# Layer feed-forward: four of the eight down products of a pair in three passes, their parts from a second gelu on ScalarE and a difference on VectorE

## The chip, the core and the metric

The kernel runs on one core of a Trainium2 chip. The metric is the device time of one execution in microseconds (us). The engines are TensorE (PE in the rows; its weight loads are PEld), VectorE (DVE), ScalarE (ACT), GpSimd (POOL) and SyncE (SP, which only starts DMAs here). Each works through its own queue in order and waits on semaphores.

## The reference

Eight sequences of 512 tokens pass through three parts that are added up along the way:

```python
h = tok(x)                       # gather, one softmax attention, feed-forward, layer norms
h = h + attn(layernorm(h))       # 4 layers, below
h = h + moe(layernorm(h))        # gate, 8 experts, top 2

for i in range(4):               # attn: 8 heads, width 128
    h = layer_norm(x) * ln1_g[i] + ln1_b[i]
    x = x + causal_linear_attn(h @ wq[i], h @ wk[i], h @ wv[i]) @ wo[i] + bo[i]
    h = layer_norm(x) * ln2_g[i] + ln2_b[i]
    x = x + gelu(h @ w1[i] + b1[i]) @ w2[i] + b2[i]      # 128 -> 512 -> 128
```

The change lies in the last line, in all four layers. Everything is float32, to a tight tolerance.

## The kernel before, in words

Sequences are worked on in pairs; slot s is 0 or 1 within a pair, and there are four pairs. Every engine has its own program, written out by hand in the order in which it runs, with semaphores between them: there is no scheduler. The stages follow one another: token attention, token feed-forward, then per layer attention (four pairs) and feed-forward (four pairs), then the mixture of experts.

The feed-forward of a pair has eight units u: units 0 to 3 are the four 128-wide blocks of the hidden layer for slot 0, units 4 to 7 those for slot 1.

- **TensorE** makes the up product of a unit (`ff_up`) in three passes over parts in a reduced float32 format (fp32r): high weights by high input, high by low, low by high. Input and weights were split before into a rounded high part and a low remainder. It writes one of four PSUM banks. The down product of a unit (two instructions on full float32, from g and w_f) adds to the bank of its slot. Up products run two units ahead (`ff_lead`). In between stand groups of four transposes: of the normalised input of the next pair (`norm_transposes`, n), and of the result (`ff_transposes`, yT), which is computed transposed.
- **ScalarE** turns each bank into g by one gelu with bias; it also scales the transposed input (`ff_affine`, hT), and adds the bias to the down sum (`ff_bias`, yT).
- **VectorE** normalises the input of the next pair (`prepare`: four TENSOR_SCALAR a slot, line 650), adds the result to x and takes its statistics (`ff_residual`), and splits hT into parts (`split_input`: a CAST, then a difference).
- **GpSimd** makes reciprocal standard deviations, and in attention the running sums over buckets (`contexts`, line 478), the bias on x (`attn_front`), and the parts of weights (`split`: a product by one, then a difference): w1 once a layer, early in attention, and a quarter of the mixture's weights (w_up, w_dn) once a layer, at the start of the feed-forward.

The first pair's units 0 and 1 are made while attention ends: TensorE issues up 0, the last attention output of slot 0, up 1, that of slot 1, then up 2 and so on. VectorE takes those two outputs into x, with statistics, before its first `prepare`. In the mixture stage half of the down products already go in three passes (hid_hi, hid_lo, w_dn_hi, w_dn_lo), with parts made on GpSimd.

Of the kernel before, what the change touches and what calls it, by code (L numbers as in the profile page):

```python
# [67 lines left out]
def build(nc, ids, emb, pos, consts, tok_w, tok_rows, attn_w, attn_bo, ffn_w, moe_up, moe_dn, moe_down, moe_c, out):  # L68
# [7 lines left out]
    with ctx:  # L76
# [3 lines left out]
        def sem(name):  # L80
            return ctx.enter_context(nc.semaphore(name))
# [117 lines left out]
        d_start = sem("d_start")  # L199
        d_la, d_bo, d_f, d_up, d_down, d_out = (sem(f"d_{k}") for k in ("la", "bo", "f", "up", "down", "out"))  # L200
        d_gather = sem2("d_gather")
        setup_pool, setup_dve = sem("setup_pool"), sem("setup_dve")
        dve_steps = {k: sem(f"dve_steps_{k}") for k in ("su", *DVE_STEPS)}
        pool_steps = {k: sem(f"pool_steps_{k}") for k in POOL_STEPS}
# [18 lines left out]
        h_aff, h_hi_ready, h_split = sem2("h_aff"), sem2("h_hi_ready"), sem2("h_split")  # L223
        w1_hi_ready, w1_split = sem("w1_hi_ready"), sem("w1_split")

# [44 lines left out]
        def _(sp):  # L270
# [13 lines left out]
            sp.dma_start(w_dn[:, :], moe_dn[:, 0:DN_COLS]).then_inc(d_up, 16)  # L284
            sp.dma_start(w_down[:, :], moe_down).then_inc(d_down, 16)
            with sp.Fori(0, LAYERS - 1) as l:
# [43 lines left out]
        def _(pool):  # L330
# [127 lines left out]
            def layer_phases(layer, first=False, last=False):  # L458
# [51 lines left out]
                pool.wait_ge(d_f, layer * 16 + 32)  # L510
                split(w1_hi[:, :], w1_lo[:, :], w_f[:, 0:FF], w1_hi_ready, layer + 2, w1_split)
                with pool.Fori(1, PAIRS) as pair:
# [115 lines left out]
        def _(dve):  # L628
# [36 lines left out]

            def prepare(pair, k):

                nxt = (pair + 1) % PAIRS
                for s in range(2):
# [15 lines left out]
            ins.then_inc(setup_dve, 1)  # L685
            dve.tensor_reduce(b2_sum[:, :], c_moe[:, E + J * E:], AX.X, ALU.add).then_inc(dve_steps["su"], 1)
            dve.wait_ge(dve_steps["su"], 1)

# [179 lines left out]
            def layer_phases(layer, first=False, last=False):  # L868
# [118 lines left out]
                stp.close()  # L987

                def ff(pair, first_pair=False, last_pair=False):
                    if not (last and last_pair):  # L990
                        prepare(pair, ff_k(pair))
                    else:
                        gate_stats(0)
                    if not first_pair:
                        ff_residual(pair - 1, 1)
                    if not last_pair:
                        ff_split(pair + 1, 0)
                    ff_residual(pair, 0)
                    if not last_pair:
                        ff_split(pair + 1, 1)  # L1000
# [66 lines left out]
        def _(act):  # L1067
# [93 lines left out]
            def feed_forward(k, f, first=False, last=None, tok=False, layer=None):  # L1161

                for u in range(2 * J):
                    act.wait_ge(z_ps, f * (2 * J) + (u + 1))
                    c = 2 * FF + 2 + u % J
                    act.activation(g[u % 4][:, :], bank(ZB[u % 4]), ACT.Gelu, bias=w_f[:, c:c + 1]).then_inc(g_ready, 1)  # L1166
                    if tok and u in TOK_INPUT:
                        s = TOK_INPUT.index(u)
                        if last is None:
                            tok_input(k + 1, s)  # L1170
                        else:
                            act.wait_ge(tok_out_ready[s], 1)
                            prepare(k, 0, s)
                    if u == 1 and not first:
                        ff_bias(f - 1, 1)
                    if u == 5:
                        next_affine(k, 0, last, layer)
                        ff_bias(f, 0)
# [120 lines left out]

            act.wait_ge(setup_dve, 2)  # L1300
            input_hi(0)
# [9 lines left out]
        def _(pe):  # L1311
# [109 lines left out]

            def feed_forward(k, f, first=False, last=None):

                for u in range(2 * J):
                    if u + ff_lead < 2 * J:
                        ff_up(f, u + ff_lead)
                    elif not last:
                        ff_up(f + 1, u + ff_lead - 2 * J)
                    s, j = divmod(u, J)
                    pe.wait_ge(g_ready, f * (2 * J) + (u + 1))  # L1430
                    ins = pe.matmul(bank(YB[s]), w_f[:, FF + j * P:FF + (j + 1) * P], g[u % 4][:, :],  # L1431
                                    start=(j == 0), stop=(j == J - 1))
                    if j == J - 1:
                        ins.then_inc(y_ps[s], 1)
# [312 lines left out]
```

## Time and profile before

| | |
|---|---|
| three runs | median 1113.99 us (1112.73 to 1118.31) |
| the profiled execution | 1117.17 us, of which the span from first to last instruction is 1115.3 us |
| TensorE busy | 1045.0 us, 94% of the span; mean granted clock 0.983 |
| VectorE, ScalarE, GpSimd busy | 801.2 us (72%), 747.5 us (67%), 691.8 us (62%) |
| chain that ended last | PE 59%, issue 13%, POOL 13%, DVE 10%, ACT 3% |
| layer feed-forwards | four, of about 60 us each, between 263 and 697 us |

A busy share is a mean over stages with different limits, so the stages have to be read apart. Matmuls are pipelined and their ends are modelled: on TensorE the distance from one start to the next says more than a duration. In the rows, `[0.42 <-DVE x_lo L664]` means that the engine had stood idle for 0.42 us until that instruction of VectorE ended.

### The profile page before, as it was taken

The page shows a single profiled execution, that of the slowest core. Times are in us where ns is not written, and L with a number is a line of the kernel's source. Part 1 is how long each engine was busy: PE and PEld are TensorE (multiplying, and loading weights), DVE is VectorE, ACT ScalarE, POOL GpSimd, SP SyncE. Part 2 cuts the span into 40 slices and gives each one's busy share as a digit, 9 for nine tenths or more (in the row PEclk, how much of TensorE's full clock was granted, in tenths as well). Part 3 has the DMA queues.
Part 4 walks back from the last instruction along what each step waited for, and adds up shares of the span by engine and source line. Part 5 has one row for each costly group of instructions (what it writes and reads, how often), then busy time and mean ns, then how long its engine had stood idle before and what let it go on. Part 6 is the DMA issues. An engine that isn't in the chain of part 4 may idle for free.

```text
span 1115.3 us, 19534 instructions
## 1 busy us (share of the span) xinstructions
PE 1045.0 (94%) x5384; PEld 754.9 (68%) x5384; DVE 801.2 (72%) x2324; ACT 747.5 (67%) x1345; POOL 691.8 (62%) x1000
## 2 busy tenths in 40 slices
PE   5999988798999899898999899899999999999998
PEld 2766655686668766786668766576766667676765
DVE  2576788777557765676557743688888888888886
ACT  3555646465566545765566555698988888898887
POOL 7733267877238652677238631486868787786956
PEclk9999989799999999999999999899999999999999
DMA  5200000000000010000000000000000000000000
GB/s 140 63 0 1 1 0 20 1 0 14 28 20 1 1 40 1 19 0 22 18 20 1 0 1 1 0 10 11 10 9 9 9 9 9 19 9 9 9 11 9
DMA packets 14029, 15.56 MB, mean 14 GB/s; under 512 B 5152, under 2 KB 10144, under 8 KB 13856
## 3 DMA queue, kind: packets, MB, share of 16 engines
q1 hardware_dynamic: 12960, 12.93, 4.1%
q0 software_dynamic: 1024, 2.10, 0.7%
q8 instruction: 20, 0.33, 0.1%
q14 instruction: 25, 0.20, 0.1%
HBM read 12.91 MB, written 2.11 MB: 13 GB/s over the span
## 4 chain that ended last, share of the span: by engine, by line
PE 59%; issue 13%; POOL 13%; DVE 10%; ACT 3%; POOLq 1%; DMA 0%; DVEq 0%; ACTq 0%
PE ps L1655 8%; PE ps L263 6%; PE ps L1431 5%; PE ps L1618 5%; PE ps L1619 4%; PE ps L1620 4%; POOL cm L478 4%; PE ps L1483 3%; PE ps L1633 2%; PE ps L1635 2%; PE ps L1634 2%; POOL rstd L340 2%; PE ps L1516 2%; PE ps L1401 2%; PE ps L1500 2%
## 5 line engine op out<-in xcount | busy, mean ns | idle before, releaser
L1288 ACT ACTIVATE ps<-ps,c_moe 128x512 f32<-128x512 f32 x256 | 168.6, 659 | 45.3 <-DVE hT L1023 44.9
L1023 DVE TENSOR_TENSOR hT<-ps,rb 128x512 f32<-128x512 f32 x256 | 174.2, 681 | 15.1 <-PE ps L1620 14.3
L1289 ACT ACTIVATE pr<-hT,c_moe 128x512 f32<-128x512 f32 x256 | 183.5, 717 | 0.0
L1431 PE MATMUL ps<-g,w_f 128*128 128x512 f32 x320 | 165.4, 598 | 0.0
L1166 ACT ACTIVATE g<-ps,w_f 128x512 f32<-128x512 f32 x160 | 108.6, 689 | 65.6 <-PE ps L1403 65.4
L1618 PE MATMUL ps<-x_hi,w_up_hi 128*128 (+1 forms) x256 | 149.5, 584 | 2.2 <-issue 1.6
L338 POOL TENSOR_TENSOR st_nmean<-st_mv,minus_t 128x4 f32<-128x4 f32 x80 | 16.1, 201 | 170.5 <-DVE st_mv L645 170.4
L478 POOL TENSOR_TENSOR cm<-cm 128x136 f32<-128x136 f32 x192 | 90.8, 473 | 49.0 <-DVE cm L888 36.5
L1401 PE MATMUL ps<-x_hi,w_hi 128*128 128x512 f32 x160 | 103.3, 646 | 8.2 <-DVE x_lo L664 8.2
L1042 DVE TENSOR_TENSOR qT<-ps,pr 128x512 f32<-128x512 f32 x128 | 88.1, 688 | 20.1 <-ACT pr L1289 18.6
L1620 PE MATMUL ps<-x_hi,w_up_lo 128*128 (+1 forms) x256 | 101.3, 396 | 0.0
L1619 PE MATMUL ps<-x_lo,w_up_hi 128*128 (+1 forms) x256 | 101.3, 396 | 0.0
L1042 DVE TENSOR_TENSOR kT<-ps,pr 128x512 f32<-128x512 f32 x128 | 87.8, 686 | 18.7 <-ACT pr L1289 18.2
L835 DVE TENSOR_TENSOR x<-ps,x 128x512 f32 (+1 forms) x64 | 44.1, 688 | 77.9 <-PE ps L263 52.7
L590 POOL TENSOR_TENSOR hid_lo<-qT,hid_hi 128x512 fp32r<-128x512 f32 x72 | 93.0, 1291 | 4.7
L587 POOL TENSOR_TENSOR hid_hi<-qT,one_t 128x512 fp32r<-128x512 f32 x56 | 58.4, 1042 | 46.5 <-DVE qT L1042 46.5
L1655 PE MATMUL ps<-kT,w_down 128*128 128x512 f32 x144 | 74.3, 597 | 1.2 <-ACT yT L1275 1.0
L590 POOL TENSOR_TENSOR hid_lo<-kT,hid_hi 128x512 fp32r<-128x512 f32 x56 | 72.5, 1295 | 2.8
L1618 PEld LDWEIGHTS ps<-x_hi,w_up_hi 128*128 128x128 f32 x256 | 48.6, 190 | 37.3 <-issue 31.7
L1124 ACT ACTIVATE hT<-ps,w_f 128x512 f32<-128x512 f32 x40 | 30.6, 777 | 63.9 <-PE ps L263 63.9
L263 PEld LDWEIGHTS ps<-con,n 128*128 128x128 f32 x352 | 43.0, 144 | 43.5 <-issue 39.7
L1619 PEld LDWEIGHTS ps<-x_lo,w_up_hi 128*128 128x128 f32 x256 | 48.8, 191 | 31.6 <-issue 26.6
(156 smaller groups left out, 2617.8 us busy)
## 6 DMA issues: line engine op xcount, KB each, us to landing
w_f<-ffn_w SPq DMA_DIRECT2D x5, 515.5 KB, 3.3
w_up<-moe_up SPq DMA_DIRECT2D x4, 512.0 KB, 3.9
out<-h_tok SPq DMA_DIRECT2D x8, 256.0 KB, 2.3
rb<-ratio_rows SPq DMA_DIRECT2D x7, 256.0 KB, 5.0
w_la<-attn_w SPq DMA_DIRECT2D x4, 257.0 KB, 2.8
w_dn<-moe_dn SPq DMA_DIRECT2D x4, 256.0 KB, 4.1
w_down<-moe_down SPq DMA_DIRECT2D x1, 1024.0 KB, 10.7
x<-emb,idx POOLq DMA_INDIRECT x32, 2.6
```

What stands on the lines that cost most here:

```text
L478: ins = pool.tensor_tensor(cm[s][:, u, 0:CW], cm[s][:, u - 1, 0:CW], cm[s][:, u, 0:CW], ALU.add)
L590: pool.tensor_tensor(hid_lo[HB[i]][:, :], src, hid_hi[HB[i]][:, :].bitcast(F32), ALU.subtract).then_inc(hid_split, 1)
L1023: dve.tensor_tensor(z2[u % 2][:, :], bank(MZB[u % 4]), rb[:, turn(b)], ALU.mult).then_inc(mz2_ready, 1)
L1042: dve.tensor_tensor(hid[u % 4][:, :], bank(MZB[u % 4]), g2[u % 2][:, :], ALU.add).then_inc(mh_ready, 1)
L1288: act.activation(bank(MZB[u % 4]), bank(MZB[u % 4]), ACT.Gelu, bias=b1)
L1289: act.activation(g2[u % 2][:, :], z2[u % 2][:, :], ACT.Gelu, bias=b1).then_inc(mg_ready, 1)
L1401: pe.matmul(dst, w1_hi[:, w], h_hi[s], start=True, stop=False)
L1431: ins = pe.matmul(bank(YB[s]), w_f[:, FF + j * P:FF + (j + 1) * P], g[u % 4][:, :], start=(j == 0), stop=(j == J - 1))
L1618: pe.matmul(dst, w_up_hi[:, w], x1_hi[:, turn(b)], start=True, stop=False)
L1619: pe.matmul(dst, w_up_hi[:, w], x1_lo[:, turn(b)], start=False, stop=False)
L1620: pe.matmul(dst, w_up_lo[:, w], x1_hi[:, turn(b)], start=False, stop=True).then_inc(mz_ps, 1)
L1655: ins = pe.matmul(bank(MYB), w_down[:, w:w + P], hid[u % 4][:, :], start=(u == 0), stop=(u == E * J - 1))
```

## The change

In the four layers' feed-forwards (not the token one), units 0, 1, 2 and 4 of each pair have their down product made in three passes over fp32r parts, in place of the two float32 instructions. ScalarE computes the gelu of such a unit twice: once into hid_hi, which rounds it to the high part, and once in place in the PSUM bank. VectorE subtracts the one from the other into hid_lo (`gelu_lo`). GpSimd splits three of the four blocks of w2 once a layer, right behind w1. The split products stand two units later in TensorE's order than before; slot 0 therefore closes with unit 2, and its `ff_bias` and `ff_transposes` move from u = 5 to u = 6. Two semaphores are merged into others (the one for a sum in the setup, the one for the load of w_down).

In TensorE's order, first of the last pair of a layer (names carry their buffer numbers; yT1 is the result of slot 1 of the pair before). Before:

```order
L1401 MATMUL ps<-x1_hi,w1_hi 128x512
L1402 MATMUL ps<-x1_lo,w1_hi 128x512
L1403 MATMUL ps<-x1_hi,w1_lo 128x512
L1431 MATMUL ps<-g0,w_f 128x512
L1401 MATMUL ps<-x1_hi,w1_hi 128x512
L1402 MATMUL ps<-x1_lo,w1_hi 128x512
L1403 MATMUL ps<-x1_hi,w1_lo 128x512
L1431 MATMUL ps<-g1,w_f 128x512
L263 MATMUL ps<-con,yT1 128x128 x4
```

The same place in the changed kernel:

```order
L1427 MATMUL ps<-x1_hi,w1_hi 128x512
L1428 MATMUL ps<-x1_lo,w1_hi 128x512
L1429 MATMUL ps<-x1_hi,w1_lo 128x512
L1427 MATMUL ps<-x1_hi,w1_hi 128x512
L1428 MATMUL ps<-x1_lo,w1_hi 128x512
L1429 MATMUL ps<-x1_hi,w1_lo 128x512
L271 MATMUL ps<-con,yT1 128x128 x4
L1462 MATMUL ps<-hid_hi0,w2_hi 128x512
L1463 MATMUL ps<-hid_lo0,w2_hi 128x512
L1464 MATMUL ps<-hid_hi0,w2_lo 128x512
```

The transposes of yT1 now stand behind two up products, and the down products of units 0 and 1 behind them. In ScalarE's order the bias that makes yT1 stands here in the same pair, before:

```order
L1124 ACTIVATE hT1<-ps,w_f 128x512
L1252 REGISTER_ALU
L1252 COMPARE_AND_BRANCH
L1166 ACTIVATE g0<-ps,w_f 128x512
L1166 ACTIVATE g1<-ps,w_f 128x512
L1132 ACTIVATE yT1<-ps,w_f 128x512
```

and in the changed kernel:

```order
L1188 ACTIVATE hid_hi0<-ps,w_f 128x512
L1189 ACTIVATE ps<-ps,w_f 128x512
L1188 ACTIVATE hid_hi1<-ps,w_f 128x512
L1189 ACTIVATE ps<-ps,w_f 128x512
L1152 ACTIVATE yT1<-ps,w_f 128x512
```

It kept its place behind the units 0 and 1, which are four activations now. VectorE's order at the start of a layer's feed-forward, from the statistics of the last attention output on, before:

```order
L637 BN_STATS st1<-x 128x6 x4
L631 MEMSET scratch_aggr 128x1
L645 BN_AGGR st_mv1<-st1 128x2 x4
L650 TENSOR_SCALAR n0<-x,rstd,nbias 128x128 x4
L650 TENSOR_SCALAR n1<-x,rstd,nbias 128x128 x4
L662 CAST x1_hi<-hT0 128x512
```

and in the changed kernel:

```order
L654 BN_AGGR st_mv1<-st1 128x2 x4
L1000 TENSOR_TENSOR hid_lo0<-ps,hid_hi0 128x512
L659 TENSOR_SCALAR n0<-x,rstd,nbias 128x128 x4
L1000 TENSOR_TENSOR hid_lo1<-ps,hid_hi1 128x512
L659 TENSOR_SCALAR n1<-x,rstd,nbias 128x128 x4
L1000 TENSOR_TENSOR hid_lo2<-ps,hid_hi2 128x512
L1000 TENSOR_TENSOR hid_lo0<-ps,hid_hi0 128x512
L671 CAST x1_hi<-hT0 128x512
```

The four differences (units 0, 1, 2 and 4) stand between the halves of `prepare` and the CAST. The diff, cut to its core:

```diff
+FF_SPLIT = (0, 1, 2, 4)
+FF_LAG = 2
+FF_COLS = 3 * P
+FF_ORDER = [sorted(range(s * J, (s + 1) * J), key=lambda u: u + FF_LAG - 0.5 if u in FF_SPLIT else u) for s in range(2)]
+FF_OPEN, FF_CLOSE = [o[0] for o in FF_ORDER], [o[-1] for o in FF_ORDER]
...
@@ GpSimd, attention of each layer @@
-                split(w1_hi[:, :], w1_lo[:, :], w_f[:, 0:FF], w1_hi_ready, layer + 2, w1_split)
+                split(w1_hi[:, :], w1_lo[:, :], w_f[:, 0:FF], w1_hi_ready, 2 * layer + 2, w1_split)
+                split(w2_hi[:, :], w2_lo[:, :], w_f[:, FF:FF + FF_COLS], w1_hi_ready, 2 * layer + 3, w1_split, 1)
...
@@ VectorE @@
+                def gelu_lo(pair, u):
+                    dve.wait_ge(g_ready, (layer * PAIRS + pair + PAIRS) * (2 * J) + (u + 1))
+                    dve.tensor_tensor(hid_lo[u % 4][:, :], bank(ZB[u % 4]), hid_hi[u % 4][:, :].bitcast(F32),
+                                      ALU.subtract).then_inc(g_split, 1)
+
                 def ff(pair, first_pair=False, last_pair=False):
+                    gelu_lo(pair, 0)
                     if not (last and last_pair):
-                        prepare(pair, ff_k(pair))
+                        prepare(pair, ff_k(pair), (0,))
                     else:
                         gate_stats(0)
+                    gelu_lo(pair, 1)
+                    if not (last and last_pair):
+                        prepare(pair, ff_k(pair), (1,))
+                    gelu_lo(pair, 2)
                     if not first_pair:
                         ff_residual(pair - 1, 1)
+                    gelu_lo(pair, 4)
                     if not last_pair:
                         ff_split(pair + 1, 0)
                     ff_residual(pair, 0)
...
@@ ScalarE @@
+                    if u in FF_SPLIT and not tok:
+                        act.activation(hid_hi[u % 4][:, :], z, ACT.Gelu, bias=b1)
+                        act.activation(z, z, ACT.Gelu, bias=b1).then_inc(g_ready, 1)
+                    else:
+                        act.activation(g[u % 4][:, :], z, ACT.Gelu, bias=b1).then_inc(g_ready, 1)
...
                     if u == 5:
                         next_affine(k, 0, last, layer)
+                    if u == (5 if tok else 6):
                         ff_bias(f, 0)
...
@@ TensorE @@
+            def ff_down_split(f, u, opens, closes):
+
+                s, j = divmod(u, J)
+                w = slice(j * P, (j + 1) * P)
+                pe.wait_ge(g_split, (f - PAIRS) * len(FF_SPLIT) + (FF_SPLIT.index(u) + 1))
+                pe.matmul(bank(YB[s]), w2_hi[:, w], hid_hi[u % 4][:, :], start=opens, stop=False)
+                pe.matmul(bank(YB[s]), w2_hi[:, w], hid_lo[u % 4][:, :], start=False, stop=False)
+                ins = pe.matmul(bank(YB[s]), w2_lo[:, w], hid_hi[u % 4][:, :], start=False, stop=closes)
+                if closes:
+                    ins.then_inc(y_ps[s], 1)
+
+            def feed_forward(k, f, first=False, last=None, tok=False):
 
                 for u in range(2 * J):
+                    if not tok and u - FF_LAG in FF_SPLIT:
+                        ff_down_split(f, u - FF_LAG, u - FF_LAG in FF_OPEN, u - FF_LAG in FF_CLOSE)
                     if u + ff_lead < 2 * J:
                         ff_up(f, u + ff_lead)
                     elif not last:
                         ff_up(f + 1, u + ff_lead - 2 * J)
...
+                    if tok or u not in FF_SPLIT:
+                        ff_down(f, u, u % J == 0 if tok else u in FF_OPEN, u % J == J - 1 if tok else u in FF_CLOSE)
                     if u == 1 and not first:
                         ff_transposes(f - 1, 1)
                     if u == 3 and last != "gating":
                         norm_transposes(k + 1, 0, k + 1)
-                    if u == 5:
+                    if u == (5 if tok else 6):
```

## Rows read from the trace of the kernel before

Times at the start of a row are us from the span's start, then the duration in us (of a group of instructions where the row ends in a count), the engine, the source line and the operation.

**Rows 1.** Windows of 25 us: each engine's busy time, granted clock (PEclk), DMA.

```profile
300.00:325.00 25.00, 25.00 (x112) 16.85 (x111) 12.29 (x55) 15.45 (x25) 6.50 (x16) 1.00 0.07 22
```

**Rows 2.** Timeline of TensorE, layer 0, pair 1 into pair 2.

```profile
292.23 0.60 PE L263 MATMUL ps<-con,n 128*128 128x128 f32 x4
...
293.36 1.02 PE L1431 MATMUL ps<-g,w_f 128*128 128x512 f32 x2
...
294.91 1.02 PE L1431 MATMUL ps<-g,w_f 128*128 128x512 f32 x2
...
296.46 1.02 PE L1431 MATMUL ps<-g,w_f 128*128 128x512 f32 x2
297.32 0.60 PE L263 MATMUL ps<-con,yT 128*128 128x128 f32 x4
```

**Rows 3.** Timeline of TensorE in the mixture stage, up and split down.

```profile
834.03 0.40 PE L1633 MATMUL ps<-hid_hi,w_dn_hi 128*128 128x512 f32 x1
...
835.43 0.40 PE L1633 MATMUL ps<-hid_hi,w_dn_hi 128*128 128x512 f32 x1
```

**Rows 4.** The page's costliest groups, mixture stage.

```profile
L1288 ACT ACTIVATE ps<-ps,c_moe 128x512 f32<-128x512 f32 x256 | 168.6, 659 | 45.3 <-DVE hT L1023 44.9
...
L1042 DVE TENSOR_TENSOR qT<-ps,pr 128x512 f32<-128x512 f32 x128 | 88.1, 688 | 20.1 <-ACT pr L1289 18.6
```

**Rows 5.** Timeline of ScalarE, same stretch as rows 2.

```profile
293.54 1.26 ACT L1166 ACTIVATE g<-ps,w_f 128x512 f32<-128x512 f32 x2
294.68 0.69 ACT L1132 ACTIVATE yT<-ps,w_f 128x512 f32<-128x512 f32 x1
```

**Rows 6.** Timeline of TensorE, layer 0, first feed-forward pair.

```profile
266.38 1.02 PE L1431 MATMUL ps<-g,w_f 128*128 128x512 f32 x2
...
278.05 0.60 PE L263 MATMUL ps<-con,n 128*128 128x128 f32 x4
```

**Rows 7.** Timeline of VectorE, same pair and the next.

```profile
268.13 2.11 DVE L650 TENSOR_SCALAR n<-x,rstd,nbias 128x128 f32<-128x128 f32 x8
273.35 1.54 DVE L662 CAST x_hi<-hT 128x512 fp32r<-128x512 f32 x1 [3.11 <-ACT hT L1124]
...
279.50 0.43 DVE L662 CAST x_hi<-hT 128x512 fp32r<-128x512 f32 x1 [1.23 <-ACT hT L1124]
```

**Rows 8.** Timeline of GpSimd, same pair.

```profile
270.08 1.91 POOL L378 TENSOR_TENSOR w_up_hi<-w_up,one_t 128x1024 fp32r<-128x1024 f32 x1
...
272.22 2.39 POOL L381 TENSOR_TENSOR w_up_lo<-w_up,w_up_hi 128x1024 fp32r<-128x1024 f32 x1
```

**Rows 9.** Timeline of GpSimd, attention of layers 0 and 1.

```profile
221.81 6.42 POOL L478 TENSOR_TENSOR cm<-cm 128x136 f32<-128x136 f32 x12
...
340.06 1.04 POOL L378 TENSOR_TENSOR w_hi<-w_f,one_t 128x512 fp32r<-128x512 f32 x1
...
342.56 2.50 POOL L350 TENSOR_TENSOR x<-x,bo 128x512 f32 x2
345.01 3.24 POOL L478 TENSOR_TENSOR cm<-cm 128x136 f32<-128x136 f32 x6
```

**Rows 10.** Timeline of TensorE, attention of layers 0 and 1.

```profile
225.19 0.31 PE L1516 MATMUL ps<-zero_ctx,qT 128*64 128x144 f32 x1 [1.19 <-POOL cm L478]
...
349.12 0.34 PE L1516 MATMUL ps<-zero_ctx,qT 128*64 128x144 f32 x1
```

**Rows 11.** Timeline of TensorE, end of attention, layers 0 and 1.

```profile
262.00 0.66 PE L263 MATMUL ps<-con,nrm 128*128 128x128 f32 x4 [1.84 <-DVE nrm L900]
...
386.10 0.66 PE L263 MATMUL ps<-con,nrm 128*128 128x128 f32 x4 [2.08 <-DVE nrm L900]
```

**Rows 12.** Windows of 1 us behind these two, columns as in rows 1.

```profile
263.00:264.00 1.00, 1.00 (x11) 0.96 (x9) 0.01 (x1) 0.98 (x2) 0.07 (x1) 1.00 0.07 16
...
387.00:388.00 1.00, 1.00 (x5) 0.82 (x4) 0.11 (x1) 0.98 (x2) 0.00 (x0) 0.50 0.09 16
...
389.00:390.00 1.00, 1.00 (x5) 0.90 (x5) 0.37 (x1) 0.39 (x1) 0.00 (x0) 0.50 0.00 0
```

More of the change, by code:

```diff
@@ L159, in build @@
         w1_lo = sb("w1_lo", [P, FF], F32R)
+        w2_hi = sb("w2_hi", [P, FF_COLS], F32R)
+        w2_lo = sb("w2_lo", [P, FF_COLS], F32R)
         x1_hi = sb("x1_hi", [P, 2 * S], F32R)
@@ L199, in build @@
         d_start = sem("d_start")
-        d_la, d_bo, d_f, d_up, d_down, d_out = (sem(f"d_{k}") for k in ("la", "bo", "f", "up", "down", "out"))
+        d_la, d_bo, d_f, d_up, d_out = (sem(f"d_{k}") for k in ("la", "bo", "f", "up", "out"))
         d_gather = sem2("d_gather")
         setup_pool, setup_dve = sem("setup_pool"), sem("setup_dve")
-        dve_steps = {k: sem(f"dve_steps_{k}") for k in ("su", *DVE_STEPS)}
+        dve_steps = {k: sem(f"dve_steps_{k}") for k in DVE_STEPS}
         pool_steps = {k: sem(f"pool_steps_{k}") for k in POOL_STEPS}
@@ L223, in build @@
         h_aff, h_hi_ready, h_split = sem2("h_aff"), sem2("h_hi_ready"), sem2("h_split")
-        w1_hi_ready, w1_split = sem("w1_hi_ready"), sem("w1_split")
+        w1_hi_ready, w1_split, g_split = sem("w1_hi_ready"), sem("w1_split"), sem("g_split")
         gh_ready, gst_ready, gx_ready, gxT_ps, gxT_ready, gl_ps, gap_ready, xs_ready, xs_ps = (
@@ L284, in _ @@
             sp.dma_start(w_dn[:, :], moe_dn[:, 0:DN_COLS]).then_inc(d_up, 16)
-            sp.dma_start(w_down[:, :], moe_down).then_inc(d_down, 16)
+            sp.dma_start(w_down[:, :], moe_down).then_inc(d_start, 16)
             with sp.Fori(0, LAYERS - 1) as l:
@@ L664, in split_input, with prepare @@
                 dve.tensor_tensor(h_lo[s], hT[s][:, :], h_hi[s].bitcast(F32), ALU.subtract).then_inc(h_split[s], 1)
-            def prepare(pair, k):
+            def prepare(pair, k, slots=range(2)):
                 nxt = (pair + 1) % PAIRS
-                for s in range(2):
+                for s in slots:
                     dve.wait_ge(nT_ps[s], k + 1)
@@ L685, in _ @@
             ins.then_inc(setup_dve, 1)
-            dve.tensor_reduce(b2_sum[:, :], c_moe[:, E + J * E:], AX.X, ALU.add).then_inc(dve_steps["su"], 1)
-            dve.wait_ge(dve_steps["su"], 1)
+            dve.tensor_reduce(b2_sum[:, :], c_moe[:, E + J * E:], AX.X, ALU.add).then_inc(setup_dve, 1)
+            dve.wait_ge(setup_dve, 2)
             dve.tensor_scalar(b2_twice[:, :], b2_sum[:, :], 2.0, None, ALU.mult).then_inc(setup_dve, 1)
@@ L1165, in feed_forward @@
                     c = 2 * FF + 2 + u % J
-                    act.activation(g[u % 4][:, :], bank(ZB[u % 4]), ACT.Gelu, bias=w_f[:, c:c + 1]).then_inc(g_ready, 1)
+                    z, b1 = bank(ZB[u % 4]), w_f[:, c:c + 1]
+                    if u in FF_SPLIT and not tok:
[3 more added lines that the diff above has]
+                        act.activation(g[u % 4][:, :], z, ACT.Gelu, bias=b1).then_inc(g_ready, 1)
                     if tok and u in TOK_INPUT:
@@ L1298, in experts @@
                             input_hi(b + 1)
-            act.wait_ge(setup_dve, 2)
+            act.wait_ge(setup_dve, 3)
             input_hi(0)
@@ L1420, in logits, with ff_down @@
                 ins.then_inc(gl_ps, 1)
-            def feed_forward(k, f, first=False, last=None):
+            def ff_down(f, u, opens, closes):
+                s, j = divmod(u, J)
+                pe.wait_ge(g_ready, f * (2 * J) + (u + 1))
+                ins = pe.matmul(bank(YB[s]), w_f[:, FF + j * P:FF + (j + 1) * P], g[u % 4][:, :],
+                                start=opens, stop=closes)
+                if closes:
+                    ins.then_inc(y_ps[s], 1)
+            def ff_down_split(f, u, opens, closes):
+                s, j = divmod(u, J)
+                w = slice(j * P, (j + 1) * P)
[3 more added lines that the diff above has]
+                ins = pe.matmul(bank(YB[s]), w2_lo[:, w], hid_hi[u % 4][:, :], start=False, stop=closes)
+                if closes:
+                    ins.then_inc(y_ps[s], 1)
+            def feed_forward(k, f, first=False, last=None, tok=False):
                 for u in range(2 * J):
+                    if not tok and u - FF_LAG in FF_SPLIT:
+                        ff_down_split(f, u - FF_LAG, u - FF_LAG in FF_OPEN, u - FF_LAG in FF_CLOSE)
                     if u + ff_lead < 2 * J:
@@ L1428, in feed_forward @@
                         ff_up(f + 1, u + ff_lead - 2 * J)
[L1429 to L1434, printed above, removed]
+                    if tok or u not in FF_SPLIT:
+                        ff_down(f, u, u % J == 0 if tok else u in FF_OPEN, u % J == J - 1 if tok else u in FF_CLOSE)
                     if u == 1 and not first:
@@ L1458, in _ @@
                 ff_up(0, u)
-            feed_forward(0, 0, first=True)
+            feed_forward(0, 0, first=True, tok=True)
             with pe.Fori(1, PAIRS - 1) as pair:
-                feed_forward(pair, pair)
-            feed_forward(PAIRS - 1, PAIRS - 1, last="attention")
+                feed_forward(pair, pair, tok=True)
+            feed_forward(PAIRS - 1, PAIRS - 1, last="attention", tok=True)
             pe.wait_ge(setup_dve, 1)
@@ L1582, in layer_phases @@
                 pe.wait_ge(d_f, layer * 16 + 32)
-                pe.wait_ge(w1_split, layer + 2)
+                pe.wait_ge(w1_split, 2 * layer + 3)
                 for s in range(2):
@@ L1668, in _ @@
             input_transposes(0, True)
-            pe.wait_ge(d_down, 16)
+            pe.wait_ge(d_start, (STARTS + 1) * 16)
             pe.wait_ge(moe_split, 2 * LAYERS)
```

## The prediction

> **What bounds the kernel now.** I read the windows first: during a layer's feed-forward TensorE is busy 25.00 of 25 us at full granted clock, ScalarE 15.45, VectorE 12.29, GpSimd 6.50 [rows 1]. So TensorE alone sets the pace there, and a product made shorter shortens the stage, as long as its operands are there when TensorE reaches it. The timeline of TensorE gives the prices by distances from start to start. A whole down product alone takes 0.86 (296.46 to 297.32); an up and a whole one 1.55 (294.91 to 296.46), so an up takes 0.69 to 0.70; the transposes 0.44 (292.23 to 293.36 less 0.69) [rows 2]. In the mixture stage an up and a split down take 1.40 [rows 3], so a split one takes 0.70.
>
> **What it removes.** 0.15 for each product (1.55 less 1.40), four in each of 16 pairs: 64 x 0.15 = 9.6 us, 0.60 a pair. The Trainium skill, TensorE: Matmul & The Clock Gate, section Back-to-back issue gap, has N / 2.4 + 2.5 ns for a matmul alone. By that estimate a split product would take 0.65, and the saving would be 64 x 0.21 = 13.4 us; the mixture's rows show less, and the measurement decides.
>
> **What it adds in pairs 1 to 3 (12 pairs).** The transposes of yT1 need ScalarE's bias, which needed two gelus ahead of it and now needs four activations. TensorE on its part comes sooner, since two down products went behind the transposes. From the start of the transposes of n at 292.23 it has 0.44 + 0.70 + 0.86 + 0.70 + 0.70 = 3.40 us of work until it stands there. ScalarE starts the first gelu 1.31 after that same point (293.54); two gelus take 1.14 (293.54 to 294.68) and the bias 0.69 [rows 5]. The handoff to TensorE takes about 0.17: running sums that end at 221.81 + 3.21 (six of the twelve) free a matmul at 225.19 [rows 9, 10]. Sum: 1.31 + 2.28 + 0.69 + 0.17 = 4.45, so TensorE waits 1.05. I take a second gelu in place at the price of the first; the nearest row, a gelu in place in PSUM, has 0.66 apiece [rows 4], and four of those make the wait 1.41. Below, with bias and last gelu overlapping as the two gelus do (0.17 less), it is 0.88. Less the 0.60 saved, a pair loses 0.45 (bounds 0.28 and 0.81): 12 x 0.45 = **+5.4 us**. Queued behind the bias on ScalarE are only the next gelus, which have slack.
>
> **What it adds in the first pair of a layer (4 times).** TensorE now needs VectorE's differences early, and VectorE is late there: it takes the two last attention outputs into x and reaches `prepare` only at 268.13 [rows 7]. The differences stand behind that. I walk layer 0. At 266.38 TensorE has made up 2 [rows 6]; up 3 ends at 267.08. The first difference starts at 268.13. No such operation is in the layers; the nearest row, VectorE on 128x512 from PSUM and SBUF, has 0.69 with GpSimd at work beside it [rows 4]; I take 0.68. With 0.17 for the handoff down 0 starts at 268.98, a wait of 1.90. Down 0 and up 4 end at 270.38. The second difference follows half a `prepare` (2.11 for eight [rows 7], so 1.06): 268.13 + 0.68 + 1.06 + 0.68 + 0.17 = 270.72, a wait of 0.34. Down 1, up 5, down 3 (whole) and the transposes of n take 0.70 + 0.70 + 0.86 + 0.44, and TensorE stands at down 2 at 273.42.
>
> The third difference follows the other half of `prepare`, which comes up at 270.55, while GpSimd makes parts of w_up from 270.08 to 271.99 and from 272.22 to 274.61 [rows 8]. In these stretches VectorE's operations from SBUF to SBUF stand still: the CAST at 273.35 took 1.54, the one at 279.50 took 0.43 [rows 7]. `prepare` is of that kind too, and its 2.11 in one piece ended at 270.24, before GpSimd had got far. [...] One or two of the four operations fit in between 271.99 and 272.22; I let the rest wait until 274.61 and end at 275.3. The difference then ends at 276.0, and down 2 starts at 276.2: a wait of **2.8**. Bounds: 0.5 if all four slip through (start at 273.9); 4.0 if GpSimd's next product comes between too.
>
> Behind it stand down 2, up 6, up 7, down 5 (whole), down 4, the next pair's first up, down 6 (whole) and the transposes of yT0: 0.70 + 0.70 + 0.70 + 0.86 + 0.70 + 0.70 + 0.86 + 0.44 = 5.66. The second transposes of n start at 281.86; before they started at 278.05 [rows 6]. The pair loses 3.8, its saving taken in (bounds 1.5 and 5.0): 4 x 3.8 = **+15.2 us**.
>
> **The clock behind that wait.** An idle stretch of 2.08 us was followed by a window at a granted clock of 0.50, which is the 1.2 GHz level; behind one of 1.84 us it stayed at 1.00 [rows 11, 12]. Three such windows stand in a row, 387 to 390, and lose 3 x 0.50 = 1.5 us of full-rate work. My wait of 2.8 lies on the longer side: 4 x 1.5 = **+6.0 us**. Bounds are 0 and 6.0.
>
> **GpSimd's part.** The split of 384 columns of w2 stands in attention ahead of the bias and the running sums. 512 columns take 2.50 there, from 340.06 to 342.56 [rows 9], and 1024 columns take 4.53 (270.08 to 274.61) [rows 8]; 384 then take about 2.0. In layer 0 TensorE already waits for the running sums (1.19 [rows 10]), so all 2.0 count. In layer 1 the sums end at 345.01 + 3.24 = 348.25, and TensorE reaches the matmul that reads them at 349.12 [rows 9, 10]: 0.7 of slack after the handoff, 1.3 on the path. Layers 2 and 3 are taken like layer 1: 2.0 + 3 x 1.3 = **+5.9 us**. Below, 1.77 apiece (2.50 - 0.2 for each quarter less, by the difference of the two splits) gives 5.0; above, all of it in each layer gives 8.1.
>
> Taken at nothing: the second gelus elsewhere (ScalarE has 9.5 of 25 us free [rows 1], some 0.6 each for 2.3 a pair), which would cost as the bias does if ScalarE fell a unit behind; the bias of slot 0, one unit later, whose residual VectorE has about 12 of 25 us to make up; and the two merged semaphores, whose waiters come later than what now signals them.
>
> **Sum.** 5.4 + 15.2 + 6.0 + 5.9 = +32.5 us; the 9.6 is inside the first two. The profiled execution would go from 1117.17 to 1149.7. It lies 3.2 above the median of the runs, 1113.99, which becomes **1146**.
>
> **The rivals.**
> - *Prepare slips between GpSimd's operations.* Then the third wait is 0.5 and no clock falls: 4 x 1.5 + 5.4 + 5.9 = +17.3, 1131. For it: a gap of 0.23 between GpSimd's operations [rows 8]; against it: a CAST that stood still through one [rows 7].
> - *The clock falls more often,* also behind the 1.90 in the first pair, or GpSimd's third product intervenes: +45 and more, 1160 to 1168. Against it: 1.84 us left the clock alone [rows 11, 12].
> - *The other side: TensorE stays the bound all through.* Its place is the bias of slot 1: the four activations would have to take at most 3.40 - 1.31 - 0.69 - 0.17 = 1.23 us where two took 1.14, or TensorE would have to find its transposes later; and the first pair's differences and the w2 split would have to be free. Then 9.6 us go: 1104. From 0.60 a pair of wait on, the saving is gone. Only the load in rows 1 speaks for it.
> - *Nothing in sum:* the three additions come to some 10 us, as with waits of 0.6 a pair, a free first pair and a hidden split: 1108 to 1120. Every bound above would have to be beaten.
>
> **How the numbers follow.** Low: 4 x 1.5 + 12 x 0.28 + 5.0 = +14.4, 1128; high: 4 x 5.0 + 12 x 0.81 + 8.1 + 6.0 = +43.8, 1158. My forecast (1138 to 1160) has 0.58, slipping through (1120 to 1138) 0.24, the worse clock 0.07, nothing in sum 0.06, faster 0.05. The range is 1126 to 1160, which leaves out the worse clock, the two last cases and a piece of the second. A change of 0.5%, 5.6 us, is about what a measurement of this kernel can tell from none; faster than that 0.05, within 0.06, slower 0.89.
>
> **What the profile after would show.** Split downs 0.70 apart; TensorE idle about 1 us ahead of the transposes of yT1, put down to ScalarE's bias; in each first pair three waits on VectorE's differences, 1.9, 0.3 and 2.8, with a `prepare` half near 5 us and the granted clock at 0.50 behind the last; GpSimd's two operations on 384 columns near 0.9 each, and a longer wait for the running sums. The prediction is wrong if gelus in place in PSUM overlap more than shown, if `prepare` isn't held up, or if the clock stays.

## The result and the profile after

| | before | after |
|---|---|---|
| median, range (4 runs each) | 1114.11 us (1112.73 to 1118.31) | 1141.99 us (1141.79 to 1145.38) |
| ratio, 95% interval | | 1.0239 [1.0218, 1.0259] |
| profiled execution, span | 1117.17, 1115.3 us | 1145.38, 1143.5 us |
| TensorE busy | 1045.0 us | 1040.2 us |

The kernel became 28 us slower, though TensorE was busy 5 us less. Times below are in us. The timeline of TensorE in layer 0 of the changed kernel, first pair and the three behind it:

```profile
269.89 0.40 PE L1429 MATMUL ps<-x_hi,w_lo 128*128 128x512 f32 x1
...
271.90 0.50 PE L1462 MATMUL ps<-hid_hi,w_hi 128*128 128x512 f32 x1 [1.61 <-DVE hid_lo L1000]
...
275.87 0.60 PE L271 MATMUL ps<-con,n 128*128 128x128 f32 x4
279.23 0.50 PE L1462 MATMUL ps<-hid_hi,w_hi 128*128 128x512 f32 x1 [2.76 <-DVE hid_lo L1000]
...
284.97 0.60 PE L271 MATMUL ps<-con,n 128*128 128x128 f32 x4
...
288.11 0.40 PE L1429 MATMUL ps<-x_hi,w_lo 128*128 128x512 f32 x1
289.33 0.66 PE L271 MATMUL ps<-con,yT 128*128 128x128 f32 x4 [0.82 <-ACT yT L1152]
...
303.86 0.66 PE L271 MATMUL ps<-con,yT 128*128 128x128 f32 x4 [0.82 <-ACT yT L1152]
...
318.41 0.66 PE L271 MATMUL ps<-con,yT 128*128 128x128 f32 x4 [0.82 <-ACT yT L1152]
```

In the first pair TensorE has made its last up product at 270.12 (269.89 and a pass of 0.23) and starts the first split product 1.78 us later. It ends the transposes of n at 276.31 and waits 2.92 for the third. The second transposes of n stand at 284.97, against 278.05 in [rows 6]. In the later pairs the transposes of yT1 come 0.99 behind the end of the up before them (288.34 to 289.33), and pairs follow at 14.53 and 14.55 us; in [rows 2] no row of that stretch had an idle entry.

VectorE, first pair (timeline), and the four operations of the second half of `prepare` one by one (shortest, median and longest in ns, first and last start):

```profile
271.19 0.66 DVE L1000 TENSOR_TENSOR hid_lo<-ps,hid_hi 128x512 fp32r<-128x512 f32 x1
271.76 1.12 DVE L659 TENSOR_SCALAR n<-x,rstd,nbias 128x128 f32<-128x128 f32 x4
272.79 0.68 DVE L1000 TENSOR_TENSOR hid_lo<-ps,hid_hi 128x512 fp32r<-128x512 f32 x1
273.39 5.19 DVE L659 TENSOR_SCALAR n<-x,rstd,nbias 128x128 f32<-128x128 f32 x4
278.50 1.28 DVE L1000 TENSOR_TENSOR hid_lo<-ps,hid_hi 128x512 fp32r<-128x512 f32 x2
```

```profile
L659 DVE TENSOR_SCALAR n<-x,rstd,nbias x4: 350/1346/2385, 273.4 to 277.5; 128x128 f32<-128x128 f32 x4
```

GpSimd in the same stretch:

```profile
273.03 1.89 POOL L386 TENSOR_TENSOR w_up_hi<-w_up,one_t 128x1024 fp32r<-128x1024 f32 x1
...
275.15 2.35 POOL L389 TENSOR_TENSOR w_up_lo<-w_up,w_up_hi 128x1024 fp32r<-128x1024 f32 x1
277.45 1.04 POOL L386 TENSOR_TENSOR w_dn_hi<-w_dn,one_t 128x512 fp32r<-128x512 f32 x1
```

The first half of `prepare`, ahead of GpSimd's work, took 1.12; the second took 5.19. One of its operations took 2.39, as long as w_up_lo; the last one started at 277.5, took some 1.1 and ended with w_dn_hi. The third difference, behind it, is what TensorE waited for. That answers to [rows 7, 8].

ScalarE, second pair, against [rows 5]:

```profile
286.28 0.68 ACT L1188 ACTIVATE hid_hi<-ps,w_f 128x512 fp32r<-128x512 f32 x1
286.85 0.66 ACT L1189 ACTIVATE ps<-ps,w_f 128x512 f32<-128x512 f32 x1
287.42 0.70 ACT L1188 ACTIVATE hid_hi<-ps,w_f 128x512 fp32r<-128x512 f32 x1
287.99 0.68 ACT L1189 ACTIVATE ps<-ps,w_f 128x512 f32<-128x512 f32 x1
288.56 0.71 ACT L1152 ACTIVATE yT<-ps,w_f 128x512 f32<-128x512 f32 x1
```

Four gelus from 286.28 to 288.56 are 2.28 us, 0.57 apiece; the bias ends at 289.27 and TensorE starts at 289.33.

GpSimd in attention of layer 0, and TensorE's waits for the running sums in layers 0 and 1, against [rows 9, 10]:

```profile
219.06 0.82 POOL L386 TENSOR_TENSOR w_hi<-w_f,one_t 128x384 fp32r<-128x384 f32 x1
220.11 1.00 POOL L389 TENSOR_TENSOR w_lo<-w_f,w_hi 128x384 fp32r<-128x384 f32 x1
221.07 2.50 POOL L358 TENSOR_TENSOR x<-x,bo 128x512 f32 x2
```

```profile
226.88 0.31 PE L1560 MATMUL ps<-zero_ctx,qT 128*64 128x144 f32 x1 [3.17 <-POOL cm L486]
...
358.39 0.31 PE L1560 MATMUL ps<-zero_ctx,qT 128*64 128x144 f32 x1 [1.22 <-POOL cm L486]
```

The split of w2 takes 2.01 us (219.06 to 221.07); the wait in layer 0 went from 1.19 to 3.17, and layer 1 has one of 1.22 that it had not.

**Where the time went, stage by stage.** Two marks cut a layer: the products of v at its start and the last transposes ahead of the feed-forward (262.00 and 386.10 in [rows 11]). Starts of these on TensorE give, in us:

| | attention of layers 0 to 3 | feed-forward of layers 0 to 3 | stretches at half clock |
|---|---|---|---|
| before | 58.63, 56.49, 56.26, 56.38 | 67.61, 69.03, 67.78, 64.93 | 2 |
| after | 61.97, 57.52, 57.54, 57.64 | 72.56, 72.72, 74.36, 71.24 | 4 |
| after, profiled once more | 63.10, 57.50, 57.51, 57.63 | 73.80, 72.66, 74.35, 68.35 | 4 |

Attention lost 3.34 + 1.03 + 1.28 + 1.26 = 6.9 us, the feed-forwards 4.95 + 3.69 + 6.58 + 6.31 = 21.5, in sum 28.4. The last column counts, over windows of 1 us from 214 us to the end of layer 3's feed-forward, what the granted clock lacked to 1.00: it comes in pieces of 1.71 us (one of 3.41 is counted as two). The first of these rows stands behind the 2.76 us wait of layer 0, the second behind the same wait of layer 2 (columns as in [rows 1]):

```profile
280.00:281.00 1.00, 1.00 (x6) 0.78 (x6) 0.96 (x2) 0.06 (x1) 0.00 (x1) 1.00 0.00 0
...
542.00:543.00 1.00, 1.00 (x3) 0.67 (x2) 0.00 (x0) 0.98 (x3) 0.00 (x0) 0.50 0.90 205
```

### The profile page after: what moved, and what is told of

Same layout as the page of the kernel before. It is cut to its first block, busy times and chain, and to the rows that moved or that the text cites. A ratio compares the mean times of both kernels' runs of the same rounds, so it can differ in the third digit from the quotient of the medians.

```text
span 1143.5 us, 19854 instructions
## 1 busy us (share of the span) xinstructions
PE 1040.2 (91%) x5448; PEld 765.9 (67%) x5448; DVE 847.1 (74%) x2388; ACT 781.6 (68%) x1409; POOL 698.6 (61%) x1012
## 4 chain that ended last, share of the span: by engine, by line
PE 51%; POOL 14%; issue 14%; DVE 13%; ACT 6%; POOLq 1%; DMA 0%; DVEq 0%; ACTq 0%
PE ps L1699 8%; PE ps L271 5%; POOL cm L486 4%; PE ps L1662 4%; PE ps L1663 4%; PE ps L1664 4%; PE ps L1452 3%; POOL rstd L348 2%; PE ps L1527 2%; PE ps L1677 2%; PE ps L1679 2%; PE ps L1678 2%; ACT pr L1315 2%; PE ps L1560 2%; DVE n L659 2%
## 5 line engine op out<-in xcount | busy, mean ns | idle before, releaser
L1043 DVE TENSOR_TENSOR hT<-ps,rb 128x512 f32<-128x512 f32 x256 | 174.4, 681 | 15.0 <-PE ps L1664 14.2
L1452 PE MATMUL ps<-g,w_f 128*128 128x512 f32 x192 | 101.4, 610 | 0.0
L1191 ACT ACTIVATE g<-ps,w_f 128x512 f32<-128x512 f32 x96 | 66.6, 696 | 36.8 <-PE ps L1429 35.1
L1427 PE MATMUL ps<-x_hi,w_hi 128*128 128x512 f32 x160 | 79.0, 493 | 6.5 <-DVE x_lo L673 6.5
L348 POOL TENSOR_TENSOR rstd<-st_ve,mhalf_t 128x4 f32 (+1 forms) x56 | 61.9, 1105 | 9.1 <-POOL st_ve L347 8.0
```

Of the source, the lines that this page charges most:

```text
L348: stp.done(pool.tensor_tensor(rs, st_ve[s][:, :], mhalf_t[:, :], ALU.pow))
L1043: dve.tensor_tensor(z2[u % 2][:, :], bank(MZB[u % 4]), rb[:, turn(b)], ALU.mult).then_inc(mz2_ready, 1)
```

## The experiments

Ratios are to the kernel before, measured beside each run; the changed kernel's is 1.0239. The times come from four measurements, in which the median of the kernel before lay between 1114.1 and 1116.2.

**Bias of slot 1 behind unit 0.**

```diff
-                    if u == 1 and not first:
+                    if u == (1 if tok else 0) and not first:
                         ff_bias(f - 1, 1)
```

> The changed kernel with one step moved: in the layers, ScalarE's bias of slot 1 stands behind unit 0 instead of unit 1 (two activations ahead of it instead of four). Theory (the bias is late behind four activations): TensorE's wait ahead of the transposes of yT1, about 1.0 us in 12 pairs (0.82 as the row prints it), goes; the bias then ends 1.31 + 1.14 + 0.69 + 0.17 = 3.31 us after the transposes of n, and TensorE comes after 3.40. 1142 - 12 = 1130 us. Rival (the wait comes from TensorE's own order, with the transposes two products sooner, and returns at the difference of unit 1, which is now 0.57 later): 1142 - 12 x 0.4 = 1137 us or more, with a wait on VectorE's hid_lo in each pair.

Measured: 1137.3 us, ratio 1.020 [1.015, 1.025]. TensorE and then VectorE, pairs 2 and 3 of layer 0:

```profile
299.53 0.60 PE L271 MATMUL ps<-con,yT 128*128 128x128 f32 x4
...
300.33 0.50 PE L1462 MATMUL ps<-hid_hi,w_hi 128*128 128x512 f32 x1 [0.20 <-DVE hid_lo L1000]
...
314.51 0.50 PE L1462 MATMUL ps<-hid_hi,w_hi 128*128 128x512 f32 x1 [0.20 <-DVE hid_lo L1000]
```

```profile
298.53 0.39 DVE L671 CAST x_hi<-hT 128x512 fp32r<-128x512 f32 x1
298.96 0.71 DVE L673 TENSOR_TENSOR x_lo<-hT,x_hi 128x512 fp32r<-128x512 f32 x1
299.60 0.68 DVE L1000 TENSOR_TENSOR hid_lo<-ps,hid_hi 128x512 fp32r<-128x512 f32 x1
```

The wait for the bias is gone in all 12 pairs, so it was the bias; the ratio alone, whose interval overlaps with the changed kernel's, would not show it. But a pair still takes 14.18 us (300.33 to 314.51), not 13.6. The difference of unit 0 stands on VectorE behind the CAST and the difference of the input, and now comes last, in pairs 2 and 3 of layers 0 to 2. Both expectations were half right: the rival named the difference, but of unit 1 and in each pair, and it is that of unit 0.

**The same, and VectorE's order.**

```diff
                     if not last_pair:
+                        gelu_lo(pair + 1, 0)
                         ff_split(pair + 1, 1)
```

In pairs 1 to 3 the difference of unit 1 then stands ahead of `prepare`, that of unit 2 between its halves.

> ScalarE's bias of slot 1 behind unit 0, as in the run that moved it alone, and besides VectorE takes the difference of unit 0 of the next pair ahead of the CAST of slot 1, and that of unit 1 ahead of prepare. Theory (with the bias gone early, VectorE's queue became the next bound: result, statistics, CAST, input difference, then the difference of unit 0, 0.2 us late as the row prints it): the wait on hid_lo in pairs 2 and 3 goes, the pair falls from 14.2 to about 13.6 us, 1137 - 12 x 0.5 = 1131 us. Rival (another chain sets the pair at 14.2, as result to transposes to result): 1137 us.

Measured: 1132.1 us, 1.0146 [1.0107, 1.0184]. No wait is left in pairs 1 to 3 of layers 0 to 2, and a pair takes 13.5 there; the last layer has one of 1.29 on GpSimd's input for the gate. The feed-forward of layer 0 takes 69.48 us against 72.56. VectorE's queue was the next bound, as the theory said.

**First pair whole.**

```diff
+                whole = tok or first
...
-                    if u in FF_SPLIT and not tok:
+                    if u in FF_SPLIT and not whole:
```

and likewise on TensorE and VectorE.

> The changed kernel, but the first pair of each layer makes its eight down products whole, as before, without second gelus and differences. Theory (the first pair loses 3.9 us a layer because its differences stand behind VectorE's late and blocked prepare): 4 x 3.9 = 15.5 us go, and the stretches at half the granted clock behind those waits (5.1 us of full-rate work in two layers) with them, except as far as others come: 1121 to 1127 us. Rival (GpSimd's work on the mixture's weights only hands the delay on, so that pair 1 then waits on its differences): some 3 us a layer stay, 1133 us or more, with waits on hid_lo in pair 1.

Measured: 1125.7 us, 1.0088 [1.0059, 1.0117]. The feed-forward of layer 0 takes 68.68 us, 3.88 below the changed kernel's 72.56 and 1.07 above before's 67.61: three pairs that still lose 0.36. Pair 1 waits for the bias, not for a difference, so the first pair's price does not move on.

**GpSimd's parts of w_up and w_dn 20 us later.**

```diff
+                    pool.wait_ge(yT_ready[0], layer * PAIRS + (PAIRS + 2))
+                    part = bass.ds(layer * UP_COLS, UP_COLS)
```

> The changed kernel, but GpSimd makes its parts of w_up and w_dn about 20 us later in each layer, when slot 0 of pair 1 has its result (a wait on yT of slot 0, pair 1). Theory (VectorE's prepare stands still while GpSimd works from SBUF to SBUF): the second half of prepare falls from 5.19 to about 1.1 us, the third difference of the first pair ends before TensorE needs it, and the wait of 2.9 us goes in four layers, with the half-clock stretches behind it: 1125 to 1131 us; the first wait of 1.6 stays. Rival (prepare is long for a reason of its own, as its reciprocal standard deviations coming late from GpSimd): prepare stays near 5 us and the time at 1142.

Measured: 1133.2 us, 1.0163 [1.0128, 1.0197]. VectorE's second half of `prepare`, and TensorE in pair 2:

```profile
273.34 1.10 DVE L666 TENSOR_SCALAR n<-x,rstd,nbias 128x128 f32<-128x128 f32 x4
```

```profile
302.00 0.50 PE L1469 MATMUL ps<-hid_hi,w_hi 128*128 128x512 f32 x1 [0.55 <-DVE hid_lo L1007]
```

`prepare` fell from 5.19 to 1.10 and the wait of 2.9 went, as the theory had it; its time was missed by 2 us. GpSimd's work now meets VectorE in pair 2, where the difference of the input takes 1.79 at 299.55 instead of 0.69, and a new wait of 0.55 to 0.74 stands in three layers: 2 us in sum.

**The same work in pieces of 128 columns, at its old place.**

```diff
+                for c in range(8):
+                    one_part = bass.ds(layer * UP_COLS + c * C, C)
+                    ins = pool.tensor_tensor(w_up_hi[:, one_part], w_up[:, c * C:(c + 1) * C],
+                                             one_t[:, 0:1].broadcast_to([P, C]), ALU.mult)
```

> The changed kernel, but GpSimd makes its parts of w_up in 8 instructions of 128 columns each instead of one of 1024, hi and lo alike. Theory (each operation of prepare waits for one instruction of GpSimd at a time and gets in between two): the second half of prepare falls from 5.2 us to about 2 to 3, the third difference comes 2 to 3 us sooner, and the wait of 2.9 us goes nearly whole in four layers: 1130 to 1134 us. Rival (VectorE stands still through GpSimd's whole run of work): prepare stays at 5 us or more, 1142 us or more.

Measured: 1130.0 us, 1.0111 [1.0079, 1.0143]. VectorE and GpSimd:

```profile
276.28 1.55 DVE L671 TENSOR_SCALAR n<-x,rstd,nbias 128x128 f32<-128x128 f32 x4
```

```profile
275.92 2.91 POOL L540 TENSOR_TENSOR w_up_hi<-w_up,one_t 128x128 fp32r<-128x128 f32 x8
```

`prepare` takes 1.55 us right through GpSimd's run of work, less than expected, and the wait of 2.9 is gone in all four layers. So VectorE is held for one instruction of GpSimd at a time. GpSimd pays for it: 2.91 us instead of 1.89.

**w2 split at the end of attention.**

```diff
                 split(w1_hi[:, :], w1_lo[:, :], w_f[:, 0:FF], w1_hi_ready, 2 * layer + 2, w1_split)
-                split(w2_hi[:, :], w2_lo[:, :], w_f[:, FF:FF + FF_COLS], w1_hi_ready, 2 * layer + 3, w1_split, 1)
...
+                split(w2_hi[:, :], w2_lo[:, :], w_f[:, FF:FF + FF_COLS], w1_hi_ready, 2 * layer + 3, w1_split, 1)
                 stp = steps(PAIRS - 1, "la_back")
```

> The changed kernel, but GpSimd splits w2 at the end of attention, behind the last running sums, where it stands idle for 3.3 us, instead of behind w1. Theory (the split of w2 holds up the running sums of pair 1): attention gives back 3.05, 1.03, 1.28 and 1.26 us, in sum 6.6: 1135.4 us. Rival (the split there meets the last standard deviations or the first pair's differences, which then come about 2 us later): as much is lost in the first pair as attention gives back, 1142 us, with a longer wait on the first hid_lo.

Measured: 1159.5 us, 1.0373 [1.0322, 1.0424], 17 above the changed kernel; neither theory foresaw it. TensorE waits for both sets of parts ahead of its first up product, so it now stood idle until the parts of w2 were there, 2.5 in each layer:

```profile
400.40 0.79 PE L1427 MATMUL ps<-x_hi,w_hi 128*128 128x512 f32 x1 [2.53 <-POOL w_lo L389]
```

The profile also has ten stretches at half clock, counted as above, against the changed kernel's four.

**The same with the waits apart.**

```diff
-                pe.wait_ge(w1_split, 2 * layer + 3)
+                pe.wait_ge(w1_split, 2 * layer + 2)
...
+                    if u == FF_LAG and parts is not None:
+                        pe.wait_ge(w1_split, parts)
```

> As the run before it with w2 split at the end of attention, but TensorE's first up products now wait for the parts of w1 alone, and only the first split down product for those of w2; before, the ups of the first pair waited 2.5 us on GpSimd's parts of w2. Theory (the split of w2 holds up the running sums, nothing else): attention gives back 6.6 us, 1135.4 us. Rival (the split there delays the standard deviations or the first difference): the wait on the first hid_lo grows from 1.6 by up to 2.0, and the time stays at 1142 us.

> The kernel with w2 split at the end of attention and the waits apart, once more beside the changed kernel on one chip, since its profile gave back 6 to 7 us in attention but its median only 2. Theory (the split of w2 costs 6.6 us, and half-clock stretches at chance places blur a median of few runs): 5 to 7 us below the changed kernel. Rival (what attention gives back is lost again in the first pair or in the clock): within 3 us of the changed kernel.

Measured: 1139.7 us, 1.0221 [1.0187, 1.0256], and again 1141.7 us, 1.0226 [1.0199, 1.0253]. The second run stood beside the changed kernel once more:

> The changed kernel once more, nothing edited, for its half-clock stretches. In its first profile the granted clock fell behind the 2.8 us waits of the first pair in layers 2 and 3, not in 0 and 1. Theory (whether the clock falls behind such a wait differs from execution to execution): the waits come out the same to 0.1 us in all four layers, but the stretches stand in other layers or in another number, each some 1.7 us of full-rate work; the time is 1142 us with a few us between executions. Rival (it is set by what the layer does, and the waits of layers 2 and 3 are different ones): the same two layers again.

That took 1143.0 us, 1.0238 [1.0213, 1.0264]. Its waits are the same to 0.1 us, but of the third waits in the first pairs only that of layer 2 has a stretch behind it, where the first profile has one behind those of layers 2 and 3; the theory had that. TensorE, layer 0 of the first of the two:

```profile
227.48 0.31 PE L1562 MATMUL ps<-zero_ctx,qT 128*64 128x144 f32 x1 [1.17 <-POOL cm L486]
```

The wait is back at 1.17, and attention takes 58.60, 56.23, 56.23 and 56.37 us: all 6.9 us are given back, so the split of w2 held up the running sums. The first pair lost nothing by it (72.51 us in layer 0 against 72.56). Yet the medians lie only 2.3 and 1.3 us below the changed kernel's, the second measured beside it. The rival of the second run had that; the rival of the first, a longer first wait, did not come (1.70 against 1.61). The two profiles show half-clock stretches, 2 in the first and 5 in the second, three of them behind the 2.8 us waits; the one wait that was removed had a stretch behind it in six of seven profiles. In the second, all 5 stand in the feed-forwards, where the changed kernel beside it has 2: these take 5.2 longer, of the 8.2 that attention takes less. So in that execution the clock took back most of what attention gave. Whether it does so on average is open: two profiles don't settle it.

**All together:** the early bias, VectorE's order, w2 split late with the waits apart, the first pair's differences 0 and 1 ahead of the second attention output, and GpSimd's parts placed by a wait on the split input:

```diff
+                attn_residual(PAIRS - 1, stp, 0, TB[0])
+                x_stats(stp, 0, PAIRS - 1, k_of(PAIRS - 1))
+                for u in range(2):
+                    gelu_lo(0, u)
+                attn_residual(PAIRS - 1, stp, 1, TB[1])
...
+                    pool.wait_ge(h_split[0], layer * PAIRS + (PAIRS + 2))
```

> All together: early bias, VectorE's order, the first pair's differences 0 and 1 ahead of the second attention output, w2 split at the end of attention, and GpSimd's parts of w_up and w_dn at the times in pairs 0 and 1 when VectorE stands idle (after the input of the next pair is split). Theory (the four delays are separate and add up): first pair without waits over 0.5, pairs of 13.6 us, attention as before: 9.6 us saved less 1 to 4 of small waits: 1105 to 1109 us, with fewer stretches at half clock. Rival (VectorE or GpSimd is now the bound, and a delay only moves on): 1114 us or more.

Measured: 1104.8 us, ratio 0.989 [0.9859, 0.9922] to before, faster than both kernels. TensorE in pairs 1 and 2 of layer 0, and GpSimd:

```profile
280.10 0.60 PE L271 MATMUL ps<-con,yT 128*128 128x128 f32 x4
...
293.57 0.60 PE L271 MATMUL ps<-con,yT 128*128 128x128 f32 x4
```

```profile
273.70 1.89 POOL L386 TENSOR_TENSOR w_up_hi<-w_up,one_t 128x1024 fp32r<-128x1024 f32 x1 [2.45 <-DVE x_lo L684]
...
288.42 1.04 POOL L386 TENSOR_TENSOR w_dn_hi<-w_dn,one_t 128x512 fp32r<-128x512 f32 x1
```

A pair takes 13.47 us (before 14.18), no wait of TensorE is left in the feed-forwards of layers 0 to 2, and one of 1.26 on GpSimd's input for the gate in the last; they take 64.52, 64.60, 66.02 and 63.17 us, and attention takes what it took before. The delays were separate, and the saving was there under them.

## Why the prediction came out as it did

It forecast 1146 us, in a range of 1126 to 1160; 1142 was measured. Step by step:

- **The saving** held: a pair takes 14.54 less its wait of 0.99, 13.55, against 14.18 before; 0.63 less, where 0.60 was forecast. The passes of a split product start 0.23 apart (272.24 and 272.47), so it takes 0.69 to 0.70, and the estimate of 0.65 was too low.
- **The bias of slot 1**: a wait of 1.05 forecast, 0.99 measured; net 0.36 a pair instead of 0.45, so 12 x 0.36 = 4.3 us, 5.4 forecast; the handoff took 0.06 (289.27 to 289.33) where 0.17 was taken. Moving the bias took the wait away.
- **The first pair**: waits of 1.9, 0.3 and 2.8 forecast; 1.78, 0.13 and 2.92 measured. The pair lost 6.92 less the 3.05 that attention had lost ahead of it (265.05 against 262.00), 3.87; 3.8 forecast. With the stretches taken off, the four feed-forwards lost 4.6 to 5.4, where 3.87 + 3 x 0.36 gives 4.95. `prepare` was held up as forecast, but not by the same instructions: the walk let it go on at the end of w_up_lo, and in fact w_dn_hi came between too, which the bound of 4.0 and the rival of 1160 us and more had as the worse case. It cost little: with one operation left, `prepare` took 1.1 from the end of w_up_lo (277.50), and the walk had 0.7. That 2.8 came out so close is partly luck. Both runs that kept GpSimd's long instructions away from it took the wait of 2.9 away.
- **GpSimd's split of w2**: 2.0 us forecast, 2.01 measured; the stages lost 1.03 to 1.28 in layers 1 to 3 (1.3 forecast). In layer 0 they lost 3.34 rather than 2.0, because a half-clock stretch stood behind the longer wait; in the profile without that stretch (the early bias) that attention took 60.62, 1.99 above before. The waits in layer 0 had been priced, the clock behind them not. The lower bound of 1.77 does not follow from its own working: the two splits differ by 2.03 for 512 columns, 0.51 for a quarter of that, which gives 1.99.
- **The clock was the step that failed.** It rested on two rows, a wait of 2.08 with a stretch at half clock behind it and one of 1.84 without, and read a boundary out of them. The trace of before already had the other case: in layer 3 a wait of 1.84 was followed by one, as these rows of before show (the timeline of TensorE, and a window with columns as in [rows 1]).

```profile
635.55 0.75 PE L263 MATMUL ps<-con,nrm 128*128 128x128 f32 x4 [1.84 <-DVE nrm L900]
```

```profile
636.00:637.00 1.00, 1.00 (x5) 0.81 (x4) 0.56 (x1) 0.64 (x2) 0.58 (x1) 0.50 0.00 0
```

Over eleven profiles (all but that of the 1159 us run, where other waits lie between), the waits of 2.74 to 2.82 in the first pair were followed by a stretch in 9 of 24 cases, the waits of 1.84 to 2.08 at the end of attention in 13 of 44. So the 6.0 us should have been an expectation, with what before loses the same way taken off: before has 2 stretches and after 4, 2 x 1.71 = 3.4 us.

The terms without the clock come to 4.3 + 15.5 + 5.6 = 25.4 us (forecast 26.5), and 3.4 for two more stretches make 28.8; the stages show 28.4. Of the 4.6 us between the forecast sum of 32.5 and the 27.9 measured, 2.6 are the clock's term and 1.1 the pairs'; the rest is less than what executions differ by.

Of the rivals, `prepare` did not slip through: it lost a turn to each of GpSimd's three instructions. The Trainium skill, SBUF — State Buffer, section Who interferes with whom, has a lock on a port pair that GpSimd shares with VectorE operations such as tensor_scalar in a two-port mode, held for a whole instruction. The run with pieces of 128 columns agrees (1.55 instead of 5.19 us). The differences, which take one input from PSUM, went at 0.66 to 0.68 throughout. "TensorE stays the bound" was worth its 9.6 us after all, but only once the bias, VectorE's order and GpSimd's work were moved too: the run with all of it lies 11.4 below the kernel before measured beside it. Waits of 0.2 to 0.5 on the split input, which before had in each first pair, are 1.3 of that.

## What to carry to other kernels

A product made cheaper on the engine that sets the pace pays only if every operand comes sooner as well. Walk each queue that makes a new operand, from the last thing ahead of it, above all at the start of a stage, where the queues are still full of the stage before. When a queue comes loose, look for the next one at once: behind ScalarE's bias stood VectorE's difference, and a pair still took 14.2 us instead of 13.5. And work that runs in a free engine's idle time can hold its neighbour if its instructions are long, as here; place it where the neighbour is idle, or cut it up and pay for the pieces.

## What the runs showed of the hardware

- Stretches at half clock (0.50, the 1.2 GHz level) came in pieces of 1.71 us of full-rate work, at other waits in two profiles of one and the same kernel: behind 227, 541 and 670 us (the last twice as long) in one, behind 224 (twice as long), 265 and 541 in the other. Two of them began within the wait itself (224 and 670). The third wait of layer 3 and a window behind it, in the first profile and then in the second:

```profile
671.57 0.80 PE L1462 MATMUL ps<-hid_hi,w_hi 128*128 128x512 f32 x1 [2.77 <-DVE hid_lo L1000]
```

```profile
673.00:674.00 1.00, 1.00 (x4) 0.80 (x3) 0.34 (x1) 0.00 (x0) 0.00 (x0) 0.50 0.00 0
```

```profile
672.37 0.50 PE L1462 MATMUL ps<-hid_hi,w_hi 128*128 128x512 f32 x1 [2.77 <-DVE hid_lo L1000]
```

```profile
673.00:674.00 1.00, 1.00 (x6) 0.82 (x5) 0.96 (x2) 0.00 (x0) 0.14 (x1) 1.00 0.00 0
```

A wait's length, from 1.84 to 2.82, did not tell whether a stretch followed, and no other row read here did; behind the wait of 3.17 one stood in six of seven profiles. The Trainium skill, TensorE: Matmul & The Clock Gate, section Part 1: The HAM clock gate, has one kernel start with a different number of slow matmuls from run to run; the two profiles show such a difference further on, in their layers.

- VectorE's TENSOR_SCALAR from SBUF to SBUF, 1.10 for four with GpSimd's long instructions moved away, took up to 2.39 for one beside a GpSimd instruction of 2.35, and no more than 0.48 beside instructions of 128 columns (row in the form of the one-by-one row above).

```profile
L671 DVE TENSOR_SCALAR n<-x,rstd,nbias x8: 337/392/481, 274.7 to 277.4; 128x128 f32<-128x128 f32 x8
```
